# Attentional factorization machine on eight cores: the softmax cut into pieces that are merged, score batches emptied in two steps, index rows loaded whole, and sixteen free gathers

## Chip, cores and metric

The kernel runs on the 8 cores of one Trainium2 chip. Each core takes 512 of the 4096 samples; tables and weights are repeated, and nothing passes between cores. The time is that of the slowest core, in microseconds (us).

## What is computed

```python
linear_part = sum(lin_table[x], axis=1)            # x: 4096 samples x 40 fields, vocabulary 100000
embd = V_table[x]                                  # 40 rows of 64 values for a sample
pw = embd[:, :, None, :] * embd[:, None, :, :]     # 40 x 40 pairs of fields
h = relu(pw @ W1 + b1); scores = h @ W2 + b2       # W1 64x64, W2 64x1
probs = softmax(scores, axis=2)                    # over the second field of the pair
weighted = sum(sum(probs * pw, axis=2), axis=1)
y = sigmoid(linear_part + weighted @ Wf + bf)
```

Everything is float32.

## The kernel before, in words

A core's samples are two groups (g = 0, 1) of two halves of 128. One **gather** (GpSimd, L403, an indirect DMA) fetches the rows of one field for one half of a group: 128 rows of 65 values, embedding and linear weight side by side. There are 160, number 80g + r. The first FREE*8 = 8 follow each other freely; later ones keep FLIGHT = 2 under way: each waits for the landing of the one two before it and for a small memset (`filled`, L401) that spaces them. Where a square copy (below) follows a gather, the next gather has no memset.

**TensorE** transposes four fields at a time (L429, "fields" turn), ScalarE copies them to `et` (L515). Scores are symmetric, so a group has 820 pairs. **VectorE** multiplies pairs into `prod` (L651), 1024 columns to a *unit*; 205 units hold everything, and `prod` holds RING = 6 of them, so VectorE runs at most six units ahead. For unit u TensorE multiplies by W1 (`hidden(u)`, L463, written x8 in the rows), ScalarE adds the bias and clips (`hid`, L621), and after every second unit TensorE multiplies two older units by W2 (L476). The scores of a *block* of units (BLOCKS) gather in a PSUM bank. At the block's turn ScalarE copies the bank (L583), TensorE transposes it (L433), and ScalarE empties it into `seq` (L540, L547), samples on partitions; until that is done it can take no other `hid`, and `hidden(u)` needs the PSUM pair that `hid(u-2)` frees.

GpSimd copies the scores of each field pair run from `seq` into the 40x40 table `square`, once as a row and once as a column (`square_run`, L367 and L368): run f of group 0 has f + 1 scores. Copies stand among group 1's gathers at the r listed in SQUARES_AT, the rest behind all gathers. The **softmax** is cut in parts of whole rows. For each, VectorE takes max, difference ("below"), sum, product with `dot` and its sum (L675 to L685), ScalarE the exponential between (L589). `dot` is the Wf-weighted product of two fields of a sample: small matmuls (L450, "part" turns, units 150 to 155 for group 0 and 166 to 171 for group 1), copies on ScalarE (L564, L553, L555) and transposes (L438).

Every engine runs its list strictly in the order written; the unit numbers in the tables say behind which unit a step stands. In PARTS the numbers are those for max, exponential, sum and product.

Of the kernel before, what the change touches and what calls it, by code (L numbers as in the profile page):

```python
# [35 lines left out]
BLOCKS = (32, 32, 32, 32, 32, 24, 10, 6, 5)  # L36


FREE = 1
# [13 lines left out]
SQUARES_AT = tuple(range(8, 27)) + tuple(range(44, 62))  # L53
# [16 lines left out]
def attentional_fm(nc, x_idx, lin_first, lin_last, W1, b1, W2, b2, Wf, bf, sorting, out):  # L70
# [8 lines left out]
    LASTQ = UNIT * sum(BLOCKS[:-1])  # L79
# [33 lines left out]
    assert F - EARLY == UNIT and BASE[NB - 4] < RECT < BASE[NB - 3]  # L113

    with ExitStack() as ctx:
# [16 lines left out]
        idx = sb("idx", [P, len(STREAMS), FH], I32)  # L132
# [6 lines left out]
        seq = sb("seq", [P, HALVES, LEAD + LASTQ + GAP])  # L139
# [7 lines left out]
        mx = sb("mx", [P, G, HALVES, F])  # L147
        num = sb("num", [P, G, HALVES, F])
        den = sb("den", [P, G, HALVES, F])
# [21 lines left out]
        direct = sem("direct")  # L171
# [117 lines left out]
        class Part:  # L289
            def __init__(self, g, rows, n, first, exp, sums, dots):  # L290
                self.g, self.rows, self.n = g, rows, n
                self.first, self.exp, self.sums, self.dots = first, exp, sums, dots


        R5, R6, R7 = (BASE[n] - RECT for n in range(NB - 3, NB))
        PARTS = [Part(0, ((0, 10),), 3, 160, 161, 164, 172),
                 Part(0, ((10, 20),), 3, 162, 163, 166, 174),
                 Part(0, ((20, 30),), 3, 164, 165, 168, 176),
                 Part(0, ((30, 40),), 3, 166, 167, 170, 178),
                 Part(1, ((0, R5),), 5, 192, 194, 198, 200),  # L300
                 Part(1, ((R5, R6),), 6, 203, 202, NU, NU),
                 Part(1, ((R6, R7),), 7, NU, NU, NU, NU),
                 Part(1, ((R7, F),), 8, NU, NU, NU, NU)]
        STEPS = []
        for number, part in enumerate(PARTS):
            STEPS += [(part.first, number, "max"), (part.first + 1, number, "below"), (part.sums, number, "sum"),
                      (part.dots, number, "dots"), (part.dots + 1, number, "dot sum")]
        STEPS = [s for s in sorted(STEPS, key=lambda s: s[0]) if s[0] < NU] + [
            (NU, n, what) for n in (5, 6, 7) for what in ("max", "below", "sum", "dots", "dot sum")
            if n > 5 or what not in ("max", "below")]  # L310
        ORDER_SOFT = [(number, what) for _, number, what in STEPS]
        ORDER_EXP = sorted(range(len(PARTS)), key=lambda n: (PARTS[n].exp, n))
        assert len(set(ORDER_SOFT)) == len(ORDER_SOFT) == 5 * len(PARTS)

        def soft_at(number, what):
            return ORDER_SOFT.index((number, what)) + 1

        def last_rows(h, up):

            units = range(BASE[NB - 1] + up, NU, 2)  # L320
            src = ps[:, SCORE_BANKS[(NB - 1) % 2], :].rearrange("p (r h u x t) -> p h u t x r", r=FPC, h=HALVES, u=2, x=2)
            return slice(units[0] - RECT, units[-1] - RECT + 1, 2), src[:, h, up, 0:len(units)]
# [8 lines left out]
        def squares_until(n):  # L331

            rectangles = sum(BASE[m + 1] > RECT for m in range(n + 1) if m < NB - 1)
            return len([r for r in SQUARES if last_unit(r) < BASE[n + 1]]) + rectangles

        @block.sync
        def _(sp):


            for stream in range(2):  # L340
                twice = bass.AP(tensor=x_idx.tensor, offset=FH * CELL * stream, ap=[[HALVES, 2], [FH, CELL], [1, FH - HALVES]])
                sp.dma_start(idx[:, stream, 0:FH - HALVES], twice).then_inc(idx_loaded[stream], 16)
            sp.dma_start(idx[:, 2, :], x_idx[1]).then_inc(idx_loaded[2], 16)
# [15 lines left out]
        def _(pool):  # L359
# [10 lines left out]
            def square_rectangle(n):  # L370

                first, end = max(RECT, BASE[n]), BASE[n + 1]
                pool.wait_ge(emptied, done("block", n))
                rows = slice(first - RECT, end - RECT)
                for h in range(HALVES):
                    pairs = seq[:, h, seq_at(UNIT * first):seq_at(UNIT * end)].rearrange("p (i j) -> p i j", j=UNIT)
                    nc.gpsimd.tensor_copy(square[:, 1, h, rows, EARLY:F], pairs)  # L377
                    ins = nc.gpsimd.tensor_copy(square[:, 1, h, EARLY:F, rows].rearrange("p j i -> p i j"), pairs)
                ins.then_inc(squared, 1)

            fill = 0
            for g in range(G):
                for r in range(FH):
                    number = FH * g + r
                    if r == 0:
                        pool.wait_ge(idx_loaded[2 * g], 16)
                    if g == 0 and r == FH // 2:
                        pool.wait_ge(idx_loaded[1], 16)
# [9 lines left out]
                    if number >= FREE * FPC * HALVES and (g == 0 or r - 1 not in SQUARES_AT):  # L398
# [7 lines left out]
                        in_offset=bass.IndirectOffsetOnAxis(ap=idx[:, stream, column:column + 1], axis=0)).then_inc(  # L406
# [6 lines left out]
            for n in range(NB - 4, NB - 1):  # L413
                square_rectangle(n)
# [94 lines left out]
        def _(act):  # L509
            def empty(use):  # L510
# [5 lines left out]
                elif use[0] == "block" and use[1] == NB - 1:  # L516

                    for h in range(HALVES):
                        for up in range(2):
                            rows, src = last_rows(h, up)  # L520
                            to = square[:, 1, h, rows, EARLY:F].rearrange("p t (x r) -> p t x r", r=FPC)
                            ins = nc.scalar.activation(to, src, ACT.Identity, bias=b2_col[:, 0:1])
                    ins.then_inc(emptied, 1)
                elif use[0] == "block":
                    n = use[1]
                    src = ps[:, bank, :].rearrange("p (r h v t) -> p h t v r", r=FPC, h=HALVES, v=4)
                    for stream, (g, width) in enumerate(STREAMS):
# [8 lines left out]
                        if g:  # L536
                            at = LEAD + GAP + UNIT * (BASE[n] + 2 * first)
                            for h in range(HALVES):
# [5 lines left out]
                        for h in range(HALVES):  # L544
# [4 lines left out]
                    ins.then_inc(emptied, 1)  # L549
# [35 lines left out]
            def exponential(number):  # L585
                part = PARTS[number]
                act.wait_ge(soft, soft_at(number, "below"))
                for a, b in part.rows:
                    ins = nc.scalar.activation(square[:, part.g, :, a:b, :], square[:, part.g, :, a:b, :], ACT.Exp)  # L589
                ins.then_inc(exp_done, 1)  # L590

            def before(u):
                for n in range(NB):
                    if stage_at(n) == u:
                        take_scores(n)
                for g in range(G):
                    for n in range(len(GRAM_PARTS)):
                        if PARTS_AT[g][n] - 1 == u:
                            scale(g, n)
                if u == NU:  # L600
                    exponential(len(PARTS) - 2)
                for use in events_at(u):
                    empty(use)
                if u == NU:
                    exponential(len(PARTS) - 1)
                for number in ORDER_EXP:
                    if PARTS[number].exp == u < NU:
                        exponential(number)


# [13 lines left out]
            act.wait_ge(last, 8)  # L624
# [3 lines left out]
        def _(dve):  # L628
# [27 lines left out]
            def softmax_step(number, what):  # L656
                part = PARTS[number]
                g = part.g
                if what == "max":
                    dve.wait_ge(squared, squares_until(part.n))  # L660
                    if part.n == NB - 1:
                        dve.wait_ge(direct, 1)
                elif what == "below":
                    dve.wait_ge(soft, soft_at(number, "max"))
                elif what == "sum":
                    dve.wait_ge(exp_done, ORDER_EXP.index(number) + 1)
                elif what == "dots":
                    dve.wait_ge(emptied, done("gram", g, NET - 1))
                    dve.wait_ge(soft, soft_at(number, "sum"))
                else:  # L670
                    dve.wait_ge(soft, soft_at(number, "dots"))
                for a, b in part.rows:
                    table = square[:, g, :, a:b, :]
                    if what == "max":
                        ins = nc.vector.tensor_reduce(mx[:, g, :, a:b], table, AX_X, ALU.max)  # L675
                    elif what == "below":
                        ins = nc.vector.tensor_tensor(table, table, mx[:, g, :, a:b].unsqueeze(3).to_broadcast([P, HALVES, b - a, F]),  # L677
                                                      ALU.subtract)
                    elif what == "sum":
                        ins = nc.vector.tensor_reduce(den[:, g, :, a:b], table, AX_X, ALU.add)  # L680
# [106 lines left out]
```

## Time and profile before

| | us |
|---|---|
| three runs | 453.02, 479.97, 437.93 (median 453.02) |
| profiled execution | 437.36 |
| its span, slowest core (core 1) | 435.7 |
| spans of the eight cores | 430.8, 435.7, 430.2, 434.3, 429.1, 427.4, 430.3, 427.7 |
| busy on core 1: TensorE, VectorE, ScalarE, GpSimd | 369.4, 290.9, 296.4, 251.7 |

1.66 us of the profiled execution lie outside the span. In the rows, PE is TensorE, DVE VectorE, ACT ScalarE, POOL GpSimd. A timeline row gives the start, the time, the engine and line, what is written from what, how many instructions are merged, and in brackets how long the engine was idle before and what ended that. A row's time over several instructions includes small gaps.

### The profile page before, as it was taken

The page shows a single profiled execution, that of the slowest core. Times are in us where ns is not written, and L with a number is a line of the kernel's source. Part 1 is how long each engine was busy: PE and PEld are TensorE (multiplying, and loading weights), DVE is VectorE, ACT ScalarE, POOL GpSimd, SP SyncE. Part 2 cuts the span into 40 slices and gives each one's busy share as a digit, 9 for nine tenths or more (in the row PEclk, how much of TensorE's full clock was granted, in tenths as well). Part 3 has the DMA queues.
Part 4 walks back from the last instruction along what each step waited for, and adds up shares of the span by engine and source line. Part 5 has one row for each costly group of instructions (what it writes and reads, how often), then busy time and mean ns, then how long its engine had stood idle before and what let it go on. Part 6 is the DMA issues. An engine that isn't in the chain of part 4 may idle for free.

```text
span 435.7 us, 10801 instructions; the slowest of 8 cores (427.4 to 435.7 us)
## 1 busy us (share of the span) xinstructions
PE 369.4 (85%) x3685; PEld 116.7 (27%) x3685; DVE 290.9 (67%) x395; ACT 296.4 (68%) x367; POOL 251.7 (58%) x448
## 2 busy tenths in 40 slices
PE   0329889989999898999999999988997999999830
PEld 0102212212222122222222222455433643322210
DVE  0306849498598667874788849621578587549975
ACT  1025567776777867778777887774899869878631
POOL 4777767666777776877799988867503000030310
PEclk9978999999999899999999999998999999999995
DMA  2111111111111111110010000001000000000000
GB/s 32 26 18 24 18 20 24 19 20 21 21 18 23 21 22 20 20 24 17 13 19 13 13 17 14 17 18 23 2 0 2 5 4 1 2 2 0 2 1 0
DMA packets 6655, 6.23 MB, mean 14 GB/s; under 512 B 3912, under 2 KB 4044, under 8 KB 6604
## 3 DMA queue, kind: packets, MB, share of 16 engines
q0 software_dynamic: 5120, 5.34, 7.2%
q8 instruction: 31, 0.51, 0.5%
q1 hardware_dynamic: 1484, 0.22, 0.3%
q14 instruction: 20, 0.16, 0.1%
HBM read 5.55 MB, written 0.00 MB: 13 GB/s over the span
## 4 chain that ended last, share of the span: by engine, by line
PE 70%; issue 12%; DVE 9%; ACT 7%; DVEq 0%; ACTq 0%
PE ps L463 40%; PE ps L476 19%; PE ps L450 6%; DVE prod L651 5%; PE ps L438 3%; ACT hid L621 3%; PE ps L429 2%; ACT gram L564 1%; ACT seq L547 1%; ACT scaled L576 1%; DVE square L682 1%; ACT square L589 1%; ACT et L515 1%; DVE square L677 1%; DVE num L685 1%
## 5 line engine op out<-in xcount | busy, mean ns | idle before, releaser
L621 ACT ACTIVATE hid<-ps,b_col 128x1024 f32<-128x1024 f32 x205 | 223.1, 1115 | 86.0 <-PE ps L463 74.6
L463 PE MATMUL ps<-prod,w 64*64 64x512 f32 x1640 | 216.5, 620 | 19.2 <-DVE prod L651 12.0
L651 DVE TENSOR_TENSOR prod<-et 128x1024 f32<-128x1024 f32 (+7 forms) x137 | 124.3, 957 | 50.3 <-PE ps L463 28.1
L651 DVE TENSOR_TENSOR prod<-et,ps 128x1024 f32<-128x1024 f32 (+14 forms) x177 | 124.3, 767 | 43.3 <-ACT et L515 16.4
L476 PE MATMUL ps<-hid,w_slot 128*32 128x512 f32 x820 | 110.8, 609 | 0.1
L403 POOL DMA_INDIRECT raw<-lin_first,idx x80 | 83.4, 1042 | 28.0 <-issue 20.6
L403 POOL DMA_INDIRECT raw<-lin_last,idx x80 | 84.0, 1050 | 24.7 <-issue 22.4
L463 PEld LDWEIGHTS ps<-prod,w 64*64 64x64 f32 x1640 | 51.7, 133 | 136.5 <-issue 133.1
L367 POOL COPY square<-seq 128x2 f32<-128x2 f32 (+34 forms) x77 | 25.1, 326 | 73.3 <-ACT seq L540 73.1
L401 POOL MEMSET filled<- 128x256 f32 x115 | 36.6, 319 | 18.6 <-issue 7.7
L476 PEld LDWEIGHTS ps<-hid,w_slot 128*32 128x32 f32 x820 | 16.4, 108 | 85.9 <-issue 85.8
L450 PE MATMUL ps<-scaled,et 64*40 64x40 f32 x1024 | 28.9, 277 | 7.7 <-ACT gram L564 3.5
L429 PE MATMUL ps<-ident,raw 128*128 128x128 f32 x80 | 14.0, 301 | 21.7 <-DMA raw<-lin_last,idx 21.7
L450 PEld LDWEIGHTS ps<-scaled,et 64*40 64x40 f32 x1024 | 27.0, 194 | 18.6 <-issue 18.5
L368 POOL COPY square<-seq 128x2 f32<-128x2 f32 (+19 forms) x80 | 25.5, 320 | 0.0
L515 ACT COPY et<-ps 128x512 f32<-128x512 f32 x20 | 11.6, 582 | 17.4 <-PE ps L429 17.4
L564 ACT COPY gram<-ps 104x480 f32<-104x480 f32 (+1 forms) x24 | 11.1, 516 | 13.3 <-PE ps L450 13.3
L429 PEld LDWEIGHTS ps<-ident,raw 128*128 128x128 f32 x80 | 9.0, 148 | 38.2 <-issue 38.2
L680 DVE TENSOR_REDUCE den<-square 128x20 f32<-128x800 f32 (+3 forms) x8 | 7.9, 986 | 13.0 <-ACT square L589 13.0
L377 POOL COPY square<-seq 128x88 f32<-128x88 f32 (+2 forms) x6 | 5.1, 848 | 18.9 <-ACT seq L540 18.9
L576 ACT ACTIVATE scaled<-et,wf_col 128x480 f32<-128x480 f32 (+1 forms) x24 | 14.6, 668 | 0.0
L438 PEld LDWEIGHTS ps<-ident,gram 104*128 104x128 f32 x80 | 10.4, 201 | 15.2 <-issue 15.2
(45 smaller groups left out, 109.4 us busy)
## 6 DMA issues: line engine op xcount, KB each, us to landing
raw<-lin_first,idx POOLq DMA_INDIRECT x80
raw<-lin_last,idx POOLq DMA_INDIRECT x80
idx<-x_idx SPq DMA_DIRECT2D x2, 39.0 KB
ident<-sorting SPq DMA_DIRECT2D x1, 64.0 KB
idx<-x_idx SPq DMA_DIRECT2D x1, 40.0 KB, 2.9
w<-W SPq DMA_DIRECT2D x2, 16.0 KB
b_col<-b SPq DMA_DIRECT2D x2, 0.2 KB
w_col<-W SPq DMA_DIRECT2D x2, 0.2 KB
```

The source lines that it names most:

```text
L367: nc.gpsimd.tensor_copy(square[:, g, :, a:f, f], seq[:, :, at:at + n - 1])
L368: nc.gpsimd.tensor_copy(square[:, g, :, f, a:f + 1], seq[:, :, at:at + n]).then_inc(squared, 1)
L401: nc.gpsimd.memset(filled[:], 0.0).then_inc(fills, 1)
L403: nc.gpsimd.indirect_dma_start(out=raw[:, r // HALVES, ROW * (r % HALVES):ROW * (r % HALVES + 1)], out_offset=None, in_=(lin_first, lin_la ...
L429: mm = nc.tensor.transpose(ps[:, bank, P * j:P * (j + 1)], raw[:, FPC * i + j, 1:1 + HALVES * K], ident[:])
L438: mm = nc.tensor.transpose(ps[:, bank, P * j:P * j + GP], gram[0:GP, FPC * i + j:P * F:F], ident[0:GP, 0:GP])
L450: mm = nc.tensor.matmul(ps[at:at + F, TURN_BANKS[s], F * r:F * (r + 1)], samples_of(g, s)[half, :, b + r], scaled[half, n % 2, s, :, r], s ...
L463: mm = nc.tensor.matmul(ps[K * xy:K * (xy + 1), 2 * (u % 2) + h, :], w1[half, :], prod[half, u % RING, BANK * xy:BANK * (xy + 1)], start=T ...
L476: mm = nc.tensor.matmul(ps[32 * c:32 * c + 32, SCORE_BANKS[n % 2], :], w2_slot[:, 32 * t:32 * t + 32], hid[:, u % HRING, BANK * h:BANK * ( ...
L576: nc.scalar.activation(scaled[:, n % 2, s, :, 0:rows], samples_of(g, s)[:, :, b:b + rows], ACT.Identity, scale=wf_col[:, 0:1]).then_inc(sc ...
L621: nc.scalar.activation(hid[:, u % HRING, :], z, ACT.Relu, bias=b1_col[:, 0:1]).then_inc(hid_ready, 1)
L651: ins = nc.vector.tensor_tensor(ring[:, at:at + wide * n].rearrange("p (n c) -> p n c", c=wide), et[:, g, first + wide * a:first + wide * ...
```

## The change

The diff at its core:

```diff
-BLOCKS = (32, 32, 32, 32, 32, 24, 10, 6, 5)
-FREE = 1
+BLOCKS = (32, 32, 32, 32, 32, 13, 19, 8, 5)
+FREE = 2
-SQUARES_AT = tuple(range(8, 27)) + tuple(range(44, 62))
+SQUARES_AT = tuple(range(8, 27)) + tuple(range(44, 62)) + tuple(range(65, 68))
...
+        PIECES = [Piece(0, (0, 10), ALL, 3, "table", 148, 149, 152, 169, 170),
+                  Piece(0, (10, 20), ALL, 3, "table", 150, 151, 154, 171, 172),
+                  Piece(0, (20, 30), ALL, 3, "table", 152, 153, 156, 173, 174),
+                  Piece(0, (30, 40), ALL, 3, "table", 154, 155, 158, 175, 176),
+                  Piece(1, (0, 16), (0, EARLY), 5, "table", 184, 183, 189, 193, NU),
+                  Piece(1, (16, EARLY), (0, EARLY), 5, "table", 186, 185, 191, 195, NU),
+                  Piece(1, LATE, LATE, 5, "table", 188, 187, 192, 197, 197),
+                  Piece(2, (0, R6), LATE, 6, "rows", 200, 198, NU, NU, NU),
+                  Piece(2, LATE, (0, R6), 6, "columns", 200, 198, NU, NU, NU),
...
+        MERGERS = (((0, F), (1, 4)), ((R7, F), (1, 3)))
...
-                twice = bass.AP(tensor=x_idx.tensor, offset=FH * CELL * stream, ap=[[HALVES, 2], [FH, CELL], [1, FH - HALVES]])
-                sp.dma_start(idx[:, stream, 0:FH - HALVES], twice).then_inc(idx_loaded[stream], 16)
+                rows = x_idx[0, CELL * stream:CELL * (stream + 1), :]
+                sp.dma_start(idx[0:CELL, stream, HALVES:HALVES + FH], rows).then_inc(idx_loaded[stream], 16)
+                sp.dma_start(idx[CELL:P, stream, 0:FH], rows).then_inc(idx_loaded[stream], 16)
...
-            for n in range(NB - 4, NB - 1):
-                square_rectangle(n)
...
             def before(u):
+                if u == NU:
+                    exponential(9)
+                    exponential(10)
...
+                for use in events_at(u - 1):
+                    if halves_apart(use):
+                        empty(use, range(1, HALVES))
+                for use in events_at(u):
+                    empty(use, range(1) if halves_apart(use) else range(HALVES))
...
+                if piece.source == "rows":
+                    source = seq[:, :, seq_at(UNIT * (RECT + a)):seq_at(UNIT * (RECT + b))].rearrange("p h (i j) -> p h i j", j=UNIT)
...
+                    if g == 0:
+                        dve.wait_ge(squared, F)
```

What it does. **Gathers:** sixteen instead of eight run freely. **Indices:** each of the two index blocks of group 0 comes by two DMAs of 64 whole rows, one for each half of the partitions, instead of one of 128 shortened rows. **Batches:** the first four blocks are emptied half by half, with one `hid` between. **Softmax:** the last 32 units (8 columns by 32 rows of group 1, and their mirror) no longer go through `square` on GpSimd: VectorE reads them from `seq`. Rows whose scores come in several pieces have a max, sum and product sum for each piece, merged at the end (`merge_step`: the largest max, the exponentials of the differences, the scaled sums). Group 0's max, difference and sum stand twelve units earlier, and the copies of its last three runs stand among gathers 145 to 147 (r = 65 to 67).

On GpSimd, behind r = 61 of group 1 (`raw` is a gather, `filled` a spacing memset). Before:

```order
L368 COPY square<-seq 128x2x37
L403 DMA raw<-lin_first,idx 128x65 [waits landed0]
L401 MEMSET filled 128x256 [waits landed1,fills]
L403 DMA raw<-lin_last,idx 128x65
L401 MEMSET filled 128x256 [waits turned,lin_done,landed0,fills]
L403 DMA raw<-lin_first,idx 128x65
L401 MEMSET filled 128x256 [waits landed1,fills]
L403 DMA raw<-lin_last,idx 128x65
L401 MEMSET filled 128x256 [waits landed0,fills]
L403 DMA raw<-lin_first,idx 128x65
```

Now, from r = 65:

```order
L418 DMA raw<-lin_last,idx 128x65
L393 COPY square<-seq 128x2x37 [waits emptied]
L394 COPY square<-seq 128x2x38
L418 DMA raw<-lin_first,idx 128x65 [waits landed0]
L393 COPY square<-seq 128x2x38 [waits emptied]
L394 COPY square<-seq 128x2x39
L418 DMA raw<-lin_last,idx 128x65 [waits landed1]
L393 COPY square<-seq 128x2x39 [waits emptied]
L394 COPY square<-seq 128x2x40
```

The last three runs of group 0 have moved from behind the last gather to these three gathers.

On VectorE, from the product of unit 147 on. Before:

```order
L651 TENSOR_TENSOR prod<-et 128x1024 [waits emptied,z_done] x2
L651 TENSOR_TENSOR prod<-et 128x768 [waits emptied,z_done]
L651 TENSOR_TENSOR prod<-et 128x256 [waits emptied,z_done]
L651 TENSOR_TENSOR prod<-et 128x1024 [waits emptied,z_done] x3
L651 TENSOR_TENSOR prod<-et 128x256 [waits emptied,z_done]
L632 TENSOR_REDUCE linp<-raw 128x2 [waits landed1,landed0]
```

Now:

```order
L671 TENSOR_TENSOR prod<-et 128x1024 [waits emptied,z_done] x2
L696 TENSOR_REDUCE mx<-square 128x2x10 [waits squared]
L699 TENSOR_TENSOR square<-square,mx 128x2x400 [waits soft]
L671 TENSOR_TENSOR prod<-et 128x768 [waits emptied,z_done]
L671 TENSOR_TENSOR prod<-et 128x256 [waits emptied,z_done]
L671 TENSOR_TENSOR prod<-et 128x1024 [waits emptied,z_done]
L696 TENSOR_REDUCE mx<-square 128x2x10 [waits squared]
L699 TENSOR_TENSOR square<-square,mx 128x2x400 [waits soft]
```

Behind the product of unit 148 now stands the max of the first piece, which waits for all 40 runs of group 0 (`squared`); the products of units 149 and on stand behind it.

On VectorE, at the end, once the last block has been emptied. Before:

```order
L738 COPY linear<-ps 128x2 [waits lin_folded]
L693 RECIPROCAL den<-den 128x80 [waits soft]
L693 RECIPROCAL den<-den 128x2x27
L696 TENSOR_TENSOR num<-num,den 128x80 [waits last]
L696 TENSOR_TENSOR num<-num,den 128x2x27
L702 COPY square<-square 128x2x5x8 [waits emptied]
L675 TENSOR_REDUCE mx<-square 128x2x13 [waits squared,direct]
L677 TENSOR_TENSOR square<-square,mx 128x2x520 [waits soft]
L680 TENSOR_REDUCE den<-square 128x2x13 [waits exp_done]
L682 TENSOR_TENSOR square<-square,dot 128x2x520 [waits emptied,soft]
L685 TENSOR_REDUCE num<-square 128x2x13 [waits soft]
```

Now, the first twelve of 26 rows up to the last division:

```order
L696 TENSOR_REDUCE mx<-seq 128x2x5 [waits emptied,soft]
L696 TENSOR_REDUCE mx<-seq 128x2x8 [waits emptied,soft]
L699 TENSOR_TENSOR square<-seq,mx 128x2x5x8 [waits soft]
L699 TENSOR_TENSOR square<-seq,mx 128x2x8x5 [waits soft]
L737 TENSOR_TENSOR shares<-den,low 128x240 [waits exp_done,soft]
L737 TENSOR_TENSOR shares<-num,low 128x240
L741 TENSOR_REDUCE den<-shares 128x80 [waits soft]
L741 TENSOR_REDUCE num<-shares 128x80
L742 COPY mx<-top 128x80
L728 TENSOR_REDUCE top<-mx 128x2x13 [waits soft,neutral]
L731 TENSOR_TENSOR low<-mx,top 128x4x13 [waits soft]
L748 RECIPROCAL den<-den 128x2x27 [waits soft]
```

Five passes over 1040 values have become many over 26 to 240.

## Rows read from the trace of the kernel before

**Rows 1.** The page: span, and the chain that ended last by engine.

```profile
span 435.7 us, 10801 instructions; the slowest of 8 cores (427.4 to 435.7 us)
...
PE 70%; issue 12%; DVE 9%; ACT 7%; DVEq 0%; ACTq 0%
```

**Rows 2.** Busy time by stretch: length, then PE, PEld, DVE, ACT, POOL; clock, DMA.

```profile
280.00:308.00 28.00, 24.58 (x580) 15.86 (x584) 9.49 (x10) 17.29 (x29) 21.32 (x46) 0.94 0.09 18
...
417.60:435.70 18.10, 1.25 (x11) 0.67 (x9) 11.36 (x21) 3.23 (x8) 0.00 (x0) 0.64 0.00 1
```

**Rows 3.** Timeline of the start: gathers 0, 7 and 15, and VectorE's wait.

```profile
4.84 1.10 POOL L403 DMA_INDIRECT raw<-lin_first,idx  x1 [4.14 <-DMA idx<-x_idx]
...
13.49 0.94 POOL L403 DMA_INDIRECT raw<-lin_last,idx  x1 [0.27 <-issue]
...
26.29 0.95 POOL L403 DMA_INDIRECT raw<-lin_last,idx  x1 [0.37 <-issue]
...
28.91 0.17 DVE L632 TENSOR_REDUCE linp<-raw 128x2 f32<-128x8 f32 x1 [7.96 <-DMA raw<-lin_last,idx]
```

**Rows 4.** Timeline at the second block's turn, ScalarE and TensorE.

```profile
144.81 3.13 ACT L547 ACTIVATE seq<-ps,b_col 64x160 f32<-64x160 f32 x8
...
149.33 1.77 PE L463 MATMUL ps<-prod,w 64*64 64x512 f32 x8 [2.00 <-ACT hid L621]
...
151.03 1.94 PE L476 MATMUL ps<-hid,w_slot 128*32 128x512 f32 x8
```

**Rows 5.** Timeline of GpSimd: gathers r = 38, 62 and 67 of group 1.

```profile
204.64 1.53 POOL L403 DMA_INDIRECT raw<-lin_first,idx  x1 [0.37 <-issue]
...
267.00 1.78 POOL L403 DMA_INDIRECT raw<-lin_first,idx  x1
...
278.07 0.95 POOL L403 DMA_INDIRECT raw<-lin_last,idx  x1 [0.37 <-issue]
```

**Rows 6.** Timeline of VectorE there: products of units 147 to 153, then the next.

```profile
269.06 7.29 DVE L651 TENSOR_TENSOR prod<-et 128x1024 f32<-128x1024 f32 x8
...
279.92 3.23 DVE L651 TENSOR_TENSOR prod<-et 128x768 f32<-128x768 f32 x3 [3.50 <-ACT et L515]
```

**Rows 7.** Timeline of TensorE there: `hidden(149)`, scores, the first part turn.

```profile
277.39 1.09 PE L463 MATMUL ps<-prod,w 64*64 64x512 f32 x8
...
278.41 1.06 PE L476 MATMUL ps<-hid,w_slot 128*32 128x512 f32 x8
...
280.00 2.74 PE L450 MATMUL ps<-scaled,et 64*40 64x40 f32 x95 [0.53 <-ACT et L515]
```

**Rows 8.** Timeline of VectorE on core 0: a sum over what gather r = 63 brings.

```profile
272.43 0.17 DVE L632 TENSOR_REDUCE linp<-raw 128x2 f32<-128x8 f32 x1 [2.43 <-DMA raw<-lin_last,idx]
```

**Rows 9.** Timeline of TensorE: group 1's first part turn.

```profile
333.77 2.47 PE L450 MATMUL ps<-scaled,et 64*40 64x40 f32 x95 [1.70 <-ACT dot L555]
```

**Rows 10.** Timeline of the last units: VectorE, ScalarE, and `hidden(204)`.

```profile
391.50 1.07 DVE L675 TENSOR_REDUCE mx<-square 128x22 f32<-128x880 f32 x1 [4.61 <-POOL square L378]
...
409.79 1.21 DVE L651 TENSOR_TENSOR prod<-et 128x1024 f32<-128x1024 f32 x1
...
412.00 0.87 ACT L589 ACTIVATE square<-square 128x800 f32<-128x800 f32 x1 [2.08 <-DVE square L677]
...
414.12 1.09 PE L463 MATMUL ps<-prod,w 64*64 64x512 f32 x8 [1.42 <-ACT hid L621]
```

**Rows 11.** Timeline of the end: VectorE's passes, the last block's emptying.

```profile
416.06 0.64 DVE L675 TENSOR_REDUCE mx<-square 128x12 f32<-128x480 f32 x1
...
419.24 0.78 ACT L522 ACTIVATE square<-ps,b_col 128x24 f32<-128x24 f32 x4 [0.37 <-PE ps L433]
...
422.64 0.24 DVE L702 COPY square<-square 128x80 f32<-128x80 f32 x1
422.98 1.24 DVE L675 TENSOR_REDUCE mx<-square 128x26 f32<-128x1040 f32 x1
...
431.56 0.32 DVE L747 TENSOR_REDUCE inter<-num 128x4 f32<-128x160 f32 x1
```

More of the change, by code:

```diff
@@ L304, in attentional_fm @@
[L304 to L322, printed above, removed]
+        class Piece:
+            def __init__(self, slot, rows, columns, n, source, first, exp, sums, dots, dot_sums):
+                self.slot, self.g, self.rows, self.columns, self.n, self.source = slot, min(slot, 1), rows, columns, n, source
+                self.first, self.exp, self.sums, self.dots, self.dot_sums = first, exp, sums, dots, dot_sums
@@ L324, in attentional_fm, with raised @@
+        def raised(what):
+            return ORDER_EXP.index(what) + 1
         SQUARES = [r for r in RUNS if r[4] < UNIT * RECT]
@@ L331, in squares_until @@
         def squares_until(n):
[L333 to L334 removed]
+            return len([r for r in SQUARES if last_unit(r) < BASE[n + 1]])
         @block.sync
@@ L368, in square_run @@
                 nc.gpsimd.tensor_copy(square[:, g, :, f, a:f + 1], seq[:, :, at:at + n]).then_inc(squared, 1)
[L370 to L379, printed above, removed]
             fill = 0
@@ L509, in _, with halves_apart, empty @@
         def _(act):
-            def empty(use):
+            def halves_apart(use):
+                return use[0] == "block" and CELLS * BASE[use[1]] < STARTS[2]
+            def empty(use, halves=range(HALVES)):
                 act.wait_ge(turned, done(*use))
@@ L543, in empty @@
                         here = slice(CELL * stream, CELL * (stream + 1))
-                        for h in range(HALVES):
+                        for h in halves:
                             to = seq[here, h, at:at + cells].rearrange("p (t v r e) -> p e t v r", v=4, r=FPC, e=2)
@@ L583, in take_scores, with exponential @@
                 nc.scalar.copy(stage[:], ps[:, SCORE_BANKS[n % 2], :]).then_inc(scores_staged, 1)
[L585 to L590, printed above, removed]
+            def exponential(what):
+                if what in range(len(PIECES)):
+                    piece = PIECES[what]
+                    act.wait_ge(soft, soft_at(what, "below"))
+                    table = square[:, piece.g, :, slice(*piece.rows), slice(*piece.columns)]
+                else:
+                    rows, slots = MERGERS[what[1]]
+                    act.wait_ge(soft, soft_at("merge", what[1], "low"))
+                    table = low[:, slice(*slots), :, slice(*rows)]
+                nc.scalar.activation(table, table, ACT.Exp).then_inc(exp_done, 1)
             def before(u):
+                if u == NU:
+                    exponential(9)
+                    exponential(10)
                 for n in range(NB):
@@ L669, in softmax_step @@
                     dve.wait_ge(soft, soft_at(number, "sum"))
+                    ins = nc.vector.tensor_tensor(table, table, dot[:, g, a:b, :, c:d].rearrange("p i h j -> p h i j"), ALU.mult)
                 else:
                     dve.wait_ge(soft, soft_at(number, "dots"))
[L672 to L680, printed above, removed]
-                    elif what == "dots":
-                        ins = nc.vector.tensor_tensor(table, table, dot[:, g, a:b, :, :].rearrange("p i h j -> p h i j"),
-                                                      ALU.mult)
-                    else:
-                        ins = nc.vector.tensor_reduce(num[:, g, :, a:b], table, AX_X, ALU.add)
```

199 lines of the change are left out of this document (122 added, 77 removed).

## Prediction, written before the changed kernel ran

> **What bounds the kernel now.** I read the span and the chain that ended last first: 70% of the path is TensorE, 12% waiting at the start, 9% VectorE [rows 1]. So an edit pays where it moves TensorE: the first gathers, the places where TensorE stands still, and the 18.1 us behind its last unit, in which TensorE is busy 1.25 us and VectorE 11.36 [rows 2]. The timelines of these places come next, and above all GpSimd's, whose 160 gathers stand one behind the other: what the change asks of GpSimd earlier must be looked for there.
>
> **Start.** Gathers 0 to 7 take 13.49 - 4.84 = 8.65 us, 1.24 each; 7 to 15, with memset and wait, take 12.80, 1.60 each; VectorE waits 7.96 us for the last of them and goes on at 28.91 [rows 3]. Sixteen free gathers bring number 15 at about 4.84 + 15 x 1.24 = 23.4 instead of 26.29: -2.9. Two issues ahead of the first gather instead of one may cost up to 0.6, the spacing of the index issues, or nothing, since whole rows may land sooner; nothing shows, and I take 0.2 (an estimate). So everything, GpSimd included, runs 2.7 ahead.
> The Trainium skill speaks against halving a load: by "DMA: Bandwidth & Descriptors", section "Rules for kernel authors", two transfers to disjoint partition halves serialize, so one over all partitions is better. No row of this trace shows it; by it the 0.2 would be nearer to 0.6, inside the range below.
>
> **Block turns.** At the second turn ScalarE empties 3.13 us in one go, TensorE stands 2.00, and its next two groups take 1.77 and 1.94 instead of 1.09 and 1.06, nearly double, as at the lower of its two clock levels (1.2 against 2.4 GHz) [rows 4, 7]. In halves of 1.56 with a `hid` between, the total is the same but neither wait exceeds about 1 us. On this core the turn gives back some 2 us; the other three emptied apart are shorter (2.0 us), together perhaps 0.8. So TensorE and VectorE would come to unit 148 about 2.7 + 2.8 = 5.5 us earlier.
>
> **Unit 148: the new wait.** VectorE finishes the product of unit 148 at about 269.06 + 2 x 1.2 = 271.4 [rows 6]; 5.5 earlier, 265.9. There it must now wait for all 40 score runs of group 0, and the last of them is copied behind gather r = 67, which GpSimd issues at 278.07 in the profiled execution [rows 5]. While VectorE multiplies operands that both lie in SBUF (group 1), GpSimd needs (267.00 - 204.64)/24 = 2.60 us a gather, with issues of up to 1.78; while VectorE stands still (the 3.50 us before 279.92 [rows 6]), the issue takes 0.95 [rows 5], and a whole step about 1.65, as at the start. When VectorE came to this place in the profiled execution, 271.4, GpSimd was ending r = 63 (267.00 + 1.7 x 2.60). Now VectorE is some 5 ahead where group 1 begins and GpSimd 2.7, so GpSimd comes to the slow stretch with 2 us less of quick work done, a gather and a quarter: at 265.9 it is in r = 62. It still needs five and a half steps of 1.65, the copies in them: ready at about 275. VectorE stands 9 us.
> Behind it stand max and difference (800 values, 0.98 each by the slope of rows 11) and the product of unit 149, 1.3 by the same slope: `hidden(149)` begins at 275 + 2.0 + 1.3 = 278.3, where it began at 277.39 [rows 7]: +0.9 against before, and the 5.5 us are gone. TensorE has then stood some 6 us, three times as long as in rows 4; I add the loss seen there at the low clock level, 0.7 + 0.9 = 1.6, and take off the 0.53 wait ahead of the part turn [rows 7], which such a delay covers. **Sum at unit 150: +2.0**, between -4 (GpSimd ready at 269) and +6 (its pace stays 2.60). Other cores say the same: on core 0 VectorE already waits 2.43 us for gather r = 63 [rows 8], as do four more on theirs; GpSimd is at its limit there.
>
> **Group 0's softmax twelve units earlier.** In 280 to 308 us VectorE is busy 9.49 of 28, ScalarE 17.29 [rows 2]; twelve passes (11.8) and four exponentials (0.87 each) fit: 0. What goes is an exponential of 0.87 (one of its size is in [rows 10]) in ScalarE's busy stretch ahead of group 1's part turns, where TensorE stands 1.70 [rows 9]: -1.1 with the one behind it, at most -1.7. The sixth block's turn comes among the gram turns, where ScalarE has less room: +0.5.
>
> **Units 182 to 204.** Before, VectorE does five passes over 880 and two over 800 values there and waits 4.61 for GpSimd's copies [rows 10], 11.9 in all. A pass costs 0.13 + 0.00107 x values (0.64 for 480, 1.24 for 1040 [rows 11]). Now: eight passes over 1024, five over 128 and four over 304, 9.8 + 1.4 + 1.8 = 13.0. Its last product, which ended at 411.0 [rows 10], comes 1.1 later and still 2 ahead of `hidden(204)`. ScalarE's exponentials for the seventh block stand ahead of `hid(198)` and wait for VectorE, as the 2.08 before did, which cost TensorE 1.42 [rows 10]. One wait replaces another: 0, between -1.4 and +3.
>
> **Tail.** Before: from `hidden(204)` at 414.12 to the last reduction at 431.56, 17.4 us, most of it five passes of 1.24 and one exponential behind the last emptying [rows 10, 11]. Now the last block is emptied at the same distance, less 0.4 (two short activations for four), 414.12 + 5.4. VectorE is late by about 1.2: from its last product, 2.0 ahead of `hidden(204)`, it has 23 instructions with 5600 values in all to do first, 9.0 by the slope, less 0.4 for overlap: 6.6 behind `hidden(204)`. Then 26 rows follow to the last division: 0.24 x 14 + 0.4 x 4 + 0.21 x 6 + two reciprocals 0.8 = 7.0, overlap and waits about cancelling. 6.6 + 7.1 = 13.7: **-3.7**. If each of the 26 costs 0.1 more, -1.1; if VectorE is not late at all, -4.9.
> The Trainium skill warns of just this: "VectorE: DVE Perf Modes", in the section on the TRN2 errata, says that many small tiles pay a fixed latency each, about 150 cycles. That is 0.16 us by the page (an estimate from 0.96 GHz); the rows' 0.13 agrees, so the rule takes no more than is counted.
>
> **Sum.** 2.0 - 1.1 + 0.5 + 0 - 3.7 = -2.3: span 433.4, with the 1.66 outside it 435.1 us against 437.36. The median of 453.02 lies 3.6% above the profiled execution and the lowest run, 437.93, near it; the forecast is for executions like those two.
>
> **Rivals.** *A, the copies are ready in time.* If GpSimd has all 40 runs by the time VectorE comes, the start and the turns stay gained: 435.1 - 0.9 - 5.5 - 1.1 = 427.6. For it: copies follow gathers one by one and the gathers begin earlier. Against: r = 67 at 278.07 before, 7 us behind VectorE [rows 5, 6].
> *B, GpSimd's pace does not recover.* If it goes on at 2.60 a step while VectorE waits, six steps take 15.6 instead of 9 to 10: +5.6, and 440.7, slower than before. It decides from 2.3 us of further delay. For it: GpSimd's steps vary, and each also waits for a landing. Against: the 0.95 [rows 5].
> *C, the sixteen gathers bring nothing.* If landings, not issues, set the pace, gather 15 lands as before and GpSimd is 2.9 later at r = 67: 438.0. Against: the first eight landed in step at 1.24.
>
> **How the numbers follow.** Forecast 0.60 (432 to 438 by its bounds taken together), A 0.15, B 0.15, C 0.10. The range takes in A, C and most of B: 427.5 to 441.5. Some 2% is what a measurement here can tell from no change. Faster by that (below 428.6): most of A, 0.12. Slower (above 446): B with an overloaded VectorE at the end, 0.05. Else 0.83.
>
> **What would show it.** A wait of VectorE's max for GpSimd's copy of 80 values, some 9 us, and gathers near 1.65 within it; `hidden(149)` near 278; no 2 us stop at the second turn; sum of group 1's part turns one us shorter; from `hidden(204)` to the last reduction 13.7. No such wait at unit 148 would make the prediction wrong, and so would a wait twice as long.

## The result, and the profile after

The changed kernel is slower. It took 452.51, 462.77, 452.52 and 451.48 us (median 452.51), the kernel before 437.93, 440.13, 453.02 and 479.97 (median 446.57); the ratio is 1.0272, 95% interval 1.0217 to 1.0326. The ratio is one of fast executions alone, so 462.77, 453.02 and 479.97, each over 1.5% above the fastest of its kernel, do not enter it. The forecast was 435.1, between 427.5 and 441.5.

Look first at the spans of the cores. Rows of after: core, span, mean granted clock.

```profile
core 0: 427.9 us, clock 0.962
core 1: 427.3 us, clock 0.972
core 2: 425.6 us, clock 0.978
core 3: 426.9 us, clock 0.966
core 4: 439.2 us, clock 0.955
core 5: 449.0 us, clock 0.977
core 6: 433.0 us, clock 0.980
core 7: 449.3 us, clock 0.941
```

Cores 0 to 3 end at 425.6 to 427.9, where the eight cores of the kernel before ended at 427.4 to 435.7; cores 4 to 7, one die, end at 433.0 to 449.3. All four runs of the changed kernel show this split. So there are two questions: what the change did on cores 0 to 3, for which the forecast was made, and what happened on the other die.

The page of after, of its slowest core (core 7), against [rows 1]: TensorE's share of the path fell from 70% to 45%, GpSimd now holds 17%.

```profile
span 449.3 us, 10859 instructions; the slowest of 8 cores (425.6 to 449.3 us)
...
PE 45%; issue 19%; POOL 17%; DMA 7%; DVE 6%; ACT 6%; DVEq 0%; POOLq 0%; another core or an unknown queue 0%; SPq 0%; ACTq 0%
```

**Where the time goes: a signal of TensorE that comes 13 to 18 us late.** The timeline of core 5 (ScalarE, VectorE, TensorE; columns as in the rows ahead of the prediction):

```profile
20.45 3.69 PE L476 MATMUL ps<-prod,w 64*64 64x512 f32 x16 [2.47 <-DVE prod L671]
23.49 1.11 ACT L641 ACTIVATE hid<-ps,b_col 128x1024 f32<-128x1024 f32 x1 [4.83 <-PE ps L476]
26.56 0.17 DVE L652 TENSOR_REDUCE linp<-raw 128x2 f32<-128x8 f32 x1 [4.67 <-DMA raw<-lin_last,idx]
26.61 1.09 PE L442 MATMUL ps<-ident,raw 128*128 128x128 f32 x4 [2.46 <-DMA raw<-lin_last,idx]
42.42 1.11 ACT L641 ACTIVATE hid<-ps,b_col 128x1024 f32<-128x1024 f32 x1 [17.82 <-remote]
48.33 0.58 ACT L532 COPY et<-ps 128x512 f32<-128x512 f32 x1 [4.80 <-remote]
...
50.18 2.84 PE L476 MATMUL ps<-prod,w 64*64 64x512 f32 x12 [22.49 <-DVE prod L671]
```

TensorE has done `hidden(0)` and `hidden(1)` by 24.1 and goes on to the next fields turn at 26.61. ScalarE's second `hid` needs nothing but `hidden(1)`, yet begins at 42.42; the copy of the fields turn, done by 27.7, begins at 48.33. "remote" means that the profile saw the signal come just then, and no instruction that had ended shortly before to give it. On cores 4, 6 and 7 the same `hid` waits 13.73, 12.93 and 17.10 us; on cores 0 to 3 it starts at 23.0 to 24.1 as it should. Core 1:

```profile
24.08 1.11 ACT L641 ACTIVATE hid<-ps,b_col 128x1024 f32<-128x1024 f32 x1 [0.59 <-PE ps L476]
```

The trace also records when a signal (an update of a semaphore) comes. On core 5 the one of `hidden(1)`, whose matmuls end at 24.14, comes at 42.34. Over the whole trace of that core, 17 of TensorE's 194 recorded signals for `hid` come more than 0.5 us behind the last matmuls that could give them, but none of VectorE's 254 behind its products and none of ScalarE's 180 behind `hid`; on core 1 none of any of the three does. The gathers' landings arrive too: one starts `linp` at 26.56. VectorE and ScalarE give hardly a signal while this one is held up, so the trace does not tell whether theirs would have come through in that stretch.

The delay stays, in part: `hidden(2)` starts at 46.2 (mean of cores 4 to 7) against 29.4 (cores 0 to 3), `hidden(149)` at 290.5 against 278.6, and `hidden(204)` at 425.6 against 409.9. So 11.9 of the 16.8 us are left at unit 149, and the die loses further behind it. The kernel before shows that later loss as well: its die with late signals starts `hidden(2)` 0.1 us behind the other, `hidden(204)` 4.1. On cores 5 and 7 GpSimd, unhindered, then runs into its first square copy and waits 21 and 18 us for the block (core 5):

```profile
172.07 0.19 POOL L394 COPY square<-seq 128x2 f32<-128x2 f32 x1 [20.95 <-ACT seq L556]
```

The kernel before had a small piece of the stall at the start too. ScalarE on its core 1:

```profile
22.66 1.11 ACT L621 ACTIVATE hid<-ps,b_col 128x1024 f32<-128x1024 f32 x1 [4.95 <-PE ps L463]
...
30.14 1.11 ACT L621 ACTIVATE hid<-ps,b_col 128x1024 f32<-128x1024 f32 x1 [6.37 <-remote]
```

On its cores 0 and 3 it was 2.20 and 4.85; the die with the late signals was then the other one. It costs some 1 us there, since the next fields turn, at 28.99, is hardly earlier.

**What answers to the rows of before on core 1, whose signals are in time.** The start [rows 3], gathers 0, 7, 15 and the sum for the second fields turn:

```profile
5.44 1.10 POOL L418 DMA_INDIRECT raw<-lin_first,idx  x1 [4.74 <-DMA idx<-x_idx]
...
14.09 0.94 POOL L418 DMA_INDIRECT raw<-lin_last,idx  x1 [0.27 <-issue]
...
23.80 0.94 POOL L418 DMA_INDIRECT raw<-lin_last,idx  x1 [0.27 <-issue]
...
26.33 0.17 DVE L652 TENSOR_REDUCE linp<-raw 128x2 f32<-128x8 f32 x1 [4.62 <-DMA raw<-lin_last,idx]
```

The second block's turn [rows 4]: two halves of 1.56, and a stop of 0.42 in place of 2.00, none at a low pace after it.

```profile
137.00 1.56 ACT L556 ACTIVATE seq<-ps,b_col 64x160 f32<-64x160 f32 x4
...
139.93 1.09 PE L476 MATMUL ps<-prod,w 64*64 64x512 f32 x8 [0.42 <-ACT hid L641]
```

Unit 148 [rows 5 to 7]: gathers r = 62 and 67, the last copy for group 0, the max that waits for it, and `hidden(149)`.

```profile
265.65 0.97 POOL L418 DMA_INDIRECT raw<-lin_first,idx  x1 [0.26 <-issue]
...
273.86 0.97 POOL L418 DMA_INDIRECT raw<-lin_last,idx  x1 [0.16 <-issue]
275.04 0.25 POOL L394 COPY square<-seq 128x80 f32<-128x80 f32 x1
275.38 0.99 DVE L696 TENSOR_REDUCE mx<-square 128x20 f32<-128x800 f32 x1 [12.84 <-POOL square L394]
...
278.82 1.98 PE L476 MATMUL ps<-prod,w 64*64 64x512 f32 x8 [8.19 <-DVE prod L671]
```

Group 1's first part turn waits 0.76 [rows 9: 1.70]; then the end [rows 10, 11], `hidden(204)`, the last block's emptying, its max, the last reduction:

```profile
329.09 2.51 PE L463 MATMUL ps<-scaled,et 64*40 64x40 f32 x96 [0.76 <-ACT dot L565]
...
410.27 1.09 PE L476 MATMUL ps<-prod,w 64*64 64x512 f32 x8
...
415.40 0.49 ACT L549 ACTIVATE seq<-ps,b_col 128x48 f32<-128x48 f32 x2 [0.87 <-PE ps L446]
...
416.07 0.47 DVE L696 TENSOR_REDUCE mx<-seq 128x10 f32<-128x80 f32 x2 [0.69 <-ACT seq L549]
...
423.18 0.32 DVE L802 TENSOR_REDUCE inter<-num 128x4 f32<-128x160 f32 x1
```

To set the steps beside each other, the table takes the four cores of each trace that have no wait marked "remote": 4 to 7 of before, 0 to 3 of after. Means of the starts, in us:

| | before | after | difference | forecast |
|---|---|---|---|---|
| `hidden(2)` | 32.4 | 29.4 | -3.0 | -2.7 |
| `hidden(70)` | 149.0 | 143.1 | -5.9 | -5.5, third turn included |
| `hidden(147)` | 269.7 | 266.3 | -3.4 | |
| `hidden(150)` | 281.1 | 284.5 | +3.4 | +2.0 |
| `hidden(182)` | 371.6 | 374.5 | +2.9 | +1.4 |
| `hidden(204)` | 407.1 | 409.9 | +2.8 | +1.4 |
| last reduction | 424.5 | 422.9 | -1.6 | -2.3 |

### The profile page after: what moved, and what is told of

Read it like the earlier page. It is cut to its first block, busy times and chain, and to the rows that moved or that the text cites. A ratio compares the mean times of both kernels' runs of the same rounds, so it can differ in the third digit from the quotient of the medians.

```text
span 449.3 us, 10859 instructions; the slowest of 8 cores (425.6 to 449.3 us)
## 1 busy us (share of the span) xinstructions
PE 371.5 (83%) x3685; PEld 115.6 (26%) x3685; DVE 296.2 (66%) x436; ACT 295.7 (66%) x372; POOL 242.3 (54%) x425
## 4 chain that ended last, share of the span: by engine, by line
PE 45%; issue 19%; POOL 17%; DMA 7%; DVE 6%; ACT 6%; DVEq 0%; POOLq 0%; another core or an unknown queue 0%; SPq 0%; ACTq 0%
PE ps L476 22%; PE ps L489 12%; POOL raw L418 11%; PE ps L463 6%; DMA raw<-lin_first,idx 5%; DVE prod L671 3%; PE ps L451 3%; POOL square L393 2%; ACT hid L641 2%; POOL square L394 2%; ACT gram L574 1%; PE ps L442 1%; POOL filled L416 1%; DMA raw<-lin_last,idx 1%; DMA idx<-x_idx 1%
## 5 line engine op out<-in xcount | busy, mean ns | idle before, releaser
L671 DVE TENSOR_TENSOR prod<-et 128x1024 f32<-128x1024 f32 (+7 forms) x137 | 123.9, 956 | 38.0 <-PE ps L476 21.5
L489 PE MATMUL ps<-hid,w_slot 128*32 128x512 f32 x820 | 113.6, 620 | 0.4 <-ACT hid L641 0.4
L418 POOL DMA_INDIRECT raw<-lin_last,idx x80 | 83.1, 1039 | 28.3 <-issue 25.2
L418 POOL DMA_INDIRECT raw<-lin_first,idx x80 | 81.2, 1015 | 26.4 <-issue 19.8
L393 POOL COPY square<-seq 128x2 f32<-128x2 f32 (+34 forms) x77 | 26.6, 346 | 61.6 <-ACT seq L549 61.4
L416 POOL MEMSET filled<- 128x256 f32 x104 | 33.2, 319 | 14.7 <-issue 7.4
L394 POOL COPY square<-seq 128x2 f32<-128x2 f32 (+19 forms) x80 | 27.4, 343 | 18.3 <-ACT seq L556 18.3
L463 PEld LDWEIGHTS ps<-scaled,et 64*40 64x40 f32 x1024 | 26.5, 195 | 17.9 <-issue 17.8
L442 PEld LDWEIGHTS ps<-ident,raw 128*128 128x128 f32 x80 | 8.7, 144 | 35.7 <-issue 35.7
L706 DVE TENSOR_REDUCE den<-square 128x20 f32<-128x800 f32 (+6 forms) x13 | 8.4, 664 | 12.8 <-ACT square L604 12.8
L451 PE MATMUL ps<-ident,gram 104*128 104x104 f32 x80 | 13.5, 291 | 0.0
```

Source lines behind the costliest of these rows:

```text
L393: nc.gpsimd.tensor_copy(square[:, g, :, a:f, f], seq[:, :, at:at + n - 1])
L394: nc.gpsimd.tensor_copy(square[:, g, :, f, a:f + 1], seq[:, :, at:at + n]).then_inc(squared, 1)
L416: nc.gpsimd.memset(filled[:], 0.0).then_inc(fills, 1)
L418: nc.gpsimd.indirect_dma_start(out=raw[:, r // HALVES, ROW * (r % HALVES):ROW * (r % HALVES + 1)], out_offset=None, in_=(lin_first, lin_la ...
L442: mm = nc.tensor.transpose(ps[:, bank, P * j:P * (j + 1)], raw[:, FPC * i + j, 1:1 + HALVES * K], ident[:])
L451: mm = nc.tensor.transpose(ps[:, bank, P * j:P * j + GP], gram[0:GP, FPC * i + j:P * F:F], ident[0:GP, 0:GP])
```

## Experiments

The theory: gathers that follow each other quickly keep TensorE's signals from arriving on one die ("the disturbed die" below). Which of the two it is goes with the chip: the experiments ran on four chips, and in their traces the disturbed die is that of cores 0 to 3 on two of them (experiments 1 to 4, and 12) and that of cores 4 to 7 on the other two (5 to 8, and 9 to 11). Rivals: the index loads by halves; or the softmax pieces and the wait at unit 148. The first eight kernels went with runs of the kernel before whose medians were 441.28 and 442.75, 9 to 11 with 444.47, 12 with 442.62.

**1. The changed kernel with eight free gathers.**

```diff
-FREE = 2
+FREE = 1
```

> The changed kernel with FREE = 1: eight gathers without wait or memset, as before the change; all else of the change stays. Theory (signals held up): the gathers that follow each other at 1.22 us keep TensorE's signal to ScalarE from arriving on the cores of one die; with eight of them ScalarE's second hid waits at most about 7 us, as on cores 0, 1 and 3 before (2.2 to 6.4), the slowest core comes to 427 to 433 us and the time to 429 to 436. Rival (index loads): the four index loads by halves do it; the waits of 13 to 18 us stay and the time stays near 452. Rival (pieces): the loss is the wait for the copies at unit 148 and what follows it; the start is clean and the time is still above 445.

440.73 us, ratio to before 0.9993 (0.9944 to 1.0041): the whole loss is gone, but the time is above the 429 to 436 expected. ScalarE's second `hid` waits 2.03, 4.08, 2.73 and 4.85 us on cores 0 to 3. Core 3:

```profile
29.25 1.11 ACT L641 ACTIVATE hid<-ps,b_col 128x1024 f32<-128x1024 f32 x1 [4.85 <-remote]
```

Cores 4 to 7 end at 428.8 to 430.8, where before had 427.4 to 430.3: without the earlier start, the rest of the change brings nothing.

**2. The kernel before with sixteen free gathers,** the same line of the diff the other way.

> The kernel before with FREE = 2 alone: sixteen gathers without wait or memset. Theory (signals held up): ScalarE's second hid waits 13 to 18 us on the cores of one die and the time is 447 to 456. Rivals (index loads; pieces): no such wait, first fields turn of the second batch 2.5 us earlier, time 435 to 440.

456.78 us (451.62 to 461.20), a little above the 447 to 456 expected; before 441.28. One line makes the loss. On cores 0 to 3 the `hid` waits 13.63, 17.09, 13.05 and 17.15; core 3:

```profile
43.38 1.11 ACT L621 ACTIVATE hid<-ps,b_col 128x1024 f32<-128x1024 f32 x1 [17.15 <-remote]
```

The index loads and the pieces are not in this kernel, so neither is needed. The four other cores end at 422.8 to 426.1 us: there the sixteen gathers do bring something, 3.5 us in the mean.

**3. Spacing without the wait for landings.**

```diff
-                    if number >= FREE * FPC * HALVES and (g == 0 or r - 1 not in SQUARES_AT):
+                    if number >= FPC * HALVES and (g == 0 or r - 1 not in SQUARES_AT):
```

> The changed kernel, with the small memset put back ahead of gathers 8 to 15, but not the wait for a landing: they follow at about 1.55 us instead of 1.22. Theory in the form that the pace decides: like FREE = 1, ScalarE's second hid waits at most 7 us, time 429 to 436. Theory in the form that gathers without a landing between them decide (their number under way): the waits of 13 to 18 us and some 452 us stay. Rivals (index loads; pieces): some 452 us stays too.

440.47 us, 0.998 (0.9934 to 1.0026), by the time like eight free gathers; but the `hid` waits 3.39, 12.23, 4.84 and 11.42 us on the disturbed die. So neither form holds alone: the memset helps and does not suffice on two of four cores.

**4. The index loads of before.**

```diff
-                rows = x_idx[0, CELL * stream:CELL * (stream + 1), :]
-                sp.dma_start(idx[0:CELL, stream, HALVES:HALVES + FH], rows).then_inc(idx_loaded[stream], 16)
-                sp.dma_start(idx[CELL:P, stream, 0:FH], rows).then_inc(idx_loaded[stream], 16)
+                sp.dma_start(idx[:, stream, HALVES:FH], twice).then_inc(idx_loaded[stream], 16)
```

> The changed kernel with the index loads of before: one transfer per stream over all 128 partitions in place of two over half of them. Theory (signals held up by sixteen gathers): the waits of 13 to 18 us stay, and 448 to 456 us; the first gather is issued 0.6 us earlier, at 4.84. Rival (index loads): the waits fall to 7 us or less and the time to 429 to 436.

451.02 us; waits of 13.68, 17.09, 13.05 and 17.11. The index loads have no visible part in it. The first gather starts at 5.12 to 5.36, not at 4.84: 0.1 earlier than the changed kernel's mean of 5.37.

**5. Group 0's pieces at the units of before,** with eight free gathers; the first of the four pieces is shown.

```diff
-        PIECES = [Piece(0, (0, 10), ALL, 3, "table", 148, 149, 152, 169, 170),
+        PIECES = [Piece(0, (0, 10), ALL, 3, "table", 160, 161, 164, 172, 173),
```

> The changed kernel with FREE = 1 and group 0's pieces back at the units of before (max at 160, 162, 164, 166, dots at 172 to 178). Theory on unit 148: on the undisturbed die VectorE's wait for the copies cost 6 us at unit 150 (hidden(149) at 280.5 and 282.0 with FREE = 1, at 274.2 and 276.3 before); without it hidden(149) starts near 274, the undisturbed cores end near 423 to 425, the slowest core near 430, time 430 to 435. Rival: the passes between units 160 and 180 cost TensorE what the wait did; time 437 to 442.

440.90 us, 0.9926 (0.987 to 0.9982): above the 430 to 435 expected. VectorE's 12 us wait is gone; in its place VectorE waits 3.6 us for a gather on core 1, and `hidden(149)` starts at 275.3 to 278.5 on cores 0 to 3, 3 to 6 earlier than on the timely cores of experiment 1 (mean 281.4). These cores end at 424.5 to 428.7, three of the four 2 to 4 us above the 423 to 425 expected, and the disturbed ones at 431.5 to 438.5. There ScalarE's `gram` copies, which wait for the part turns on TensorE, lose twice as much. The waits of ScalarE in 276 to 320 us, summed, number, longest; core 1, then core 4:

```profile
ACT gram L574 <- PE ps L463: 6.1, 6, 2.0
```

```profile
ACT gram L574 <- PE ps L463: 13.0, 6, 3.5
```

**6. The same six units later than the change has it** (154 in place of 148).

> The changed kernel with FREE = 1 and group 0's pieces six units later (max at 154, 156, 158, 160). Theory on unit 148: by the time VectorE has made the product of unit 154 the copies are there or nearly; its wait falls from 11 us to 3 or less and TensorE has six units in hand; hidden(149) near 274, time 430 to 435, and as good as with the pieces at 160. Rival: GpSimd's copies come later when VectorE doesn't stand still (gathers at 2.6 us instead of 1.6), the wait moves along to unit 154 and the time stays at 437 to 442.

444.27 us, 1.0039 (0.9987 to 1.0091): a miss, above the rival's 437 to 442 too. In its trace cores 0 to 3 end at 423.8 to 428.9, as good as in experiment 5; on the disturbed die two cores lose 6.0 and 13.2 us in `gram` waits marked "remote". Why these units do worse there than 160 is not settled.

**7. No free gathers:** the memset ahead of each from the second on, eight in the free group.

```diff
-                    if number >= FREE * FPC * HALVES and (g == 0 or r - 1 not in SQUARES_AT):
+                    if number >= 1 and (g == 0 or r - 1 not in SQUARES_AT):
```

> The changed kernel with FREE = 1 and the small memset ahead of each gather from the second on. Theory (signals held up, by pace): the first eight gathers come 2.4 us later in all, and TensorE's signal is in time on both dies (ScalarE's second hid waits under 1.5 us on all cores, where it waited 2.0 to 6.0 on one die with FREE = 1); the spans of the dies come together within 3 us, time 436 to 441. Rival (the pace of the first eight doesn't matter): the waits of 2 to 6 us stay on one die, all is 2.4 later, 442 to 445.

445.02 us, 1.0042 (0.9994 to 1.0091). On all eight cores the `hid` now waits 0.59 us. Core 7, of the die that is late further on:

```profile
26.21 1.11 ACT L641 ACTIVATE hid<-ps,b_col 128x1024 f32<-128x1024 f32 x1 [0.59 <-PE ps L476]
```

So the stall at the start goes when the gathers there are spaced. But the time was missed: cores 0 to 3 end at 430.9 to 434.4, the others at 433.9 to 441.3; the signals are late on that die again at the part turns.

**8. Fewer other transfers at the start.** Group 1's indices, Wf, b2 and bf are issued after unit 11; the diff is shown in part.

```diff
+            sp.wait_ge(z_done, 12)
+            sp.dma_start(idx[:, 2, HALVES:HALVES + FH], x_idx[1]).then_inc(idx_loaded[2], 16)
...
```

> The changed kernel, sixteen free gathers, with five of SyncE's sixteen start transfers (group 1's indices, Wf twice, b2, bf) issued only after unit 11. Theory in the form that every transfer's landing counts: with 5 x 16 landings fewer in the first 14 us, ScalarE's second hid waits at most 8 us instead of 13 to 18 on the disturbed die, time 436 to 444. Form that only the gathers count: 13 to 18 us and 448 to 455 stay.

452.73 us, 1.0206 (1.0034 to 1.0379); waits of 13.72, 16.42, 12.77 and 17.09. These five of SyncE's sixteen transfers don't count.

**9. Twenty-four free gathers** (FREE = 3).

> The changed kernel with FREE = 3: twenty-four gathers without wait or memset. Theory (signals held up by quick gathers, a backlog that grows with their number): ScalarE's second hid waits 20 us or more on the disturbed die, time above 456. Rival (a fixed delay once more than some number is under way): the waits stay at 13 to 18 us, time 448 to 456.

468.72 and 490.12 us, two runs too far apart to price it; waits of 19.09, 21.45, 19.94 and 21.45 on cores 4 to 7, two of them just under the 20 expected, and further ones of up to 10.5 behind them. Core 5:

```profile
46.44 1.11 ACT L641 ACTIVATE hid<-ps,b_col 128x1024 f32<-128x1024 f32 x1 [21.45 <-remote]
```

Cores 0 to 3 end at 421.9 to 425.2. The stall grows with the number of quick gathers: at most 0.59 us without and with four (experiment 11), 7.3 with eight (experiment 6; 6.4 in the trace of before), 17.8 with sixteen, 21.5 with twenty-four.

**10 to 12. Toward a faster kernel:** experiment 5 with more memsets ahead of group 1's last gathers, four, four with only four free gathers at the start, and two.

```diff
+                        for _ in range(4 if g and r >= 64 else 1):
```

> FREE = 1, group 0's pieces at 160, and four memsets in place of one ahead of group 1's gathers from r = 64 on, so that these come at about 3 us instead of 1.7 to 2.1 while TensorE does the part turns. Theory (gathers hold up TensorE's signals, wherever they are quick): on the disturbed die ScalarE's gram copies wait for the part turns' matmuls as long as on the other die (4.7 to 6.1 us in all, where they waited 11.5 to 12.9), units 151 to 156 take 17.5 us on both dies instead of 22 to 25; slowest core 3 to 6 us earlier, time 433 to 438. Rival (something else disturbs that die there): its gram waits stay above 11 us and the time at 439 to 443.

> The same with the memset already ahead of gathers 4 to 7, so that only four gathers come free. Theory: ScalarE's second hid waits under 2 us on both dies (2.0 to 6.3 with eight free), the first batch's fields 0.7 to 1.4 us later: time 431 to 438, a tie with the eight free or up to 3 us better. Rival: all cores only 1 us later.

> FREE = 1, group 0's pieces at 160, and two memsets in place of one ahead of group 1's gathers from r = 64 on (four in the kernel measured at 0.9905 of the time before; there the last fields turn, behind unit 163, came 4 to 5 us late on every core: units 156 to 166 took 30.8 to 32.4 us on the undisturbed die, 26.6 with one memset). Theory: two space the gathers to about 2.3 us, the last one is issued near 312 us, ahead of that turn; the undisturbed die keeps its 424 to 429 us, and the disturbed one loses less than with one memset (431 to 438): slowest core 429 to 433, time 431 to 435, ratio 0.975 to 0.985. Rival (any slower pace there costs what it gives): time 436 to 440, ratio 0.99.

436.64 us, 0.9905 (0.9858 to 0.9953); 437.61, 0.9927 (0.9884 to 0.9969); 435.62, 0.9893 (0.9827 to 0.9959). The last is 1% below the kernel before, not the 2% hoped for, and nearer to its rival's forecast (0.99) than to its own. Four free gathers leave the `hid` at 0.59 on all cores and bring nothing in time. The theory on the part turns is only half borne out: with four memsets the `gram` waits of the disturbed die fell to 6.0, 11.5, 7.7 and 9.5 us, and the last fields turn came late on six of the eight cores (from `hidden(156)` to `hidden(166)` these took 32.9 to 35.7 us, the cores of experiment 5 at most 28.8); with two memsets the waits are still 11.1 us on core 1, against 6.1 on core 4:

```profile
ACT gram L575 <- PE ps L464: 11.1, 5, 5.0
```

```profile
ACT gram L575 <- PE ps L464: 6.1, 6, 2.0
```

The intervals of experiments 5 and 10 to 12 overlap: that slower gathers there help is not shown by the times.

## Why the prediction was wrong

The step that failed is the **start**: "-2.7 ... So everything, GpSimd included, runs 2.7 ahead." Its arithmetic held: gather 15 at 23.80 (23.4 forecast), the sum behind it at 26.33 instead of 28.91. The conclusion held on one die only. On the other the same sixteen gathers held TensorE's signal up by 13 to 18 us, `hidden(2)` came 13.8 later than before, and the kernel's time is that of the slowest core. The sum has no term for what the gathers do to other engines' signals. Experiment 2 shows the loss with this one line alone, experiment 1 that it goes when this line alone is put back. None of the rivals had it; rival C doubted that the gathers would land, not that they would harm others. A hint was in reach: the trace of before has the 6.37 us marked "remote" on the very core whose rows were read, and memsets that space the gathers.

**Block turns:** -5.9 at `hidden(70)` with the start, -5.5 forecast with the third turn. Right in size. The sum has all of it last to unit 148, but only -3.4 is left at unit 147. Nearly all that went is lost between units 136 and 138, where a fields turn on TensorE waits for a gather. Core 3:

```profile
250.93 0.94 PE L442 MATMUL ps<-ident,raw 128*128 128x128 f32 x4 [3.10 <-DMA raw<-lin_last,idx]
```

**Unit 148:** right in its mechanism. On core 1 the copy was ready at 275.3 (275 forecast), the gathers came at (273.86 - 265.65)/5 = 1.64 us while VectorE stood, `hidden(149)` began at 278.82 (278.3). VectorE stood 12.84, not 9, as it came earlier. The sum at unit 150 is +3.4 instead of +2.0, inside its bounds. Experiment 5 takes the wait out: `hidden(149)` 3 to 6 us earlier.

**Softmax, units 150 to 204:** -0.6 forecast, from +3.4 to +2.8 measured: right as a sum; its single terms were not all measured apart.

**Tail:** 410.27 to 423.18 is 12.9 us on core 1; mean 17.4 to 13.0, -4.4 for -3.7 forecast. From the first max of the last block to the last reduction it took 7.1 us, as forecast; VectorE came to that max 5.8 us behind `hidden(204)`, not 6.6. The sum has it late there by 1.2; it was not, and waited 0.69 for ScalarE's emptying. The rule cited from the Trainium skill, "VectorE: DVE Perf Modes", TRN2 errata, a fixed latency for each small tile, agrees: the two sums over 26 x 2 values are 0.20 to 0.21 each, and by the slope of rows 11 the 52 values account for only 0.06 of it.

**Two index issues for one** were taken at 0.2; the first gathers start at 4.83 to 5.28 before and 4.71 to 5.82 after, mean +0.4, between that and the 0.6 of one more issue. By the rule cited from the Trainium skill, "DMA: Bandwidth & Descriptors", section "Rules for kernel authors", two such transfers serialize; the +0.4 agrees in direction. With the loads of before in the changed kernel the first gathers start at 5.12 to 5.36 (experiment 4), so the halves are only a part of it.

On the timely die the sum is -1.6 (-1.7 by the spans), forecast -2.3; the two dies compared are not the same one. That it comes so near is in part luck: the sum at unit 150 was 1.4 too low, and the tail gave 0.7 more than forecast. A forecast that is right for half of the cores is wrong for the kernel.

## What to carry to other kernels

Before taking spacing out of a row of transfers, read all cores' waits that have no releaser in the profile, and ask whom the transfers may disturb, not only how soon they land. Price an edit on the slowest core of each die. A gain of 2.7 us at the head of a kernel is worth little if a later wait swallows it; of the stall at the head here, later waits swallowed less than a third (16.8 us at `hidden(2)`, 11.9 at `hidden(149)`).

## What was not expected of the hardware

Quick gathers of GpSimd, 16 at 1.22 us, delay TensorE's signals by 13 to 18 us, on the four cores of one die, never on both in one trace; 24 delay them by 19 to 21. With a memset ahead of each gather from the second on, 1.45 us apart, the start shows no such wait (experiment 7), though that die's `gram` waits stay longer later on. Pace alone does not decide: eight quick gathers with eight behind them that were spaced by a memset but waited for no landing still cost two cores 11 and 12 us (experiment 3). Landings and VectorE's signals were in time in the rows shown.

In each trace the die with late signals is also the one with fewer recorded landings (after: 1434 to 1590 a core on cores 4 to 7, 2737 to 2776 on the others), whichever die that is. Every run of the experiments comes with recorded spans and clocks of its cores, so none shows a kernel without recording. By what path gathers hold up the signals, why on one die of a chip and always the same one, and whether the recording takes part in it, these runs don't tell.
